# Output stage of a cross-attention and FP4 FFN layer: norm and packing by single query tiles, one shared identity

### Which function is being tuned?

```python
def _layernorm(x, axis=-1, eps=1e-05):
    ...
    return (x - m) / jnp.sqrt(v + eps)
def fp4_quant_dequant(x):
    # blocks of 16 along the last dim
    scale = jnp.maximum(jnp.max(jnp.abs(xb), axis=-1, keepdims=True) / 6.0, 1e-12)
    xn = xb / scale
    return _GRID[jnp.searchsorted(_MID, jnp.abs(xn))] * jnp.sign(xn) * scale
def fp4_linear(x, w):
    return jnp.einsum('bsk,nk->bsn', fp4_quant_dequant(x), fp4_quant_dequant(w))
def _L0_ffn_ref(x, w_gate, w_up, w_down):
    return fp4_linear(jax.nn.silu(fp4_linear(x, w_gate)) * fp4_linear(x, w_up), w_down)
x = x + _L0_xattn_ref(_layernorm(x), ctx, ctx, mask, Wq, bq, Wk, bk, Wv, bv, Wo, bo)   # 16 heads of 64
x = x + _L0_ffn_ref(_layernorm(x), w_gate, w_up, w_down)                                # 512 -> 1408 -> 512
```

### What does the change do?

In the output stage x is normed and packed tile by tile, each tile behind its own product, instead of in two pairs. GpSimd rounds tiles 0 to 2 and VectorE tile 3. One list orders turns, products, norms and the first gate, up and Silu steps for all three engines; product 1 comes ahead of weight items 2 and 3, product 3 and the first gate and up product ahead of the turns of the down weights, and the last weight items ahead of the turns of x tiles 2 and 3. GpSimd scales the first three weight items before it adds the bias of the output. A transpose bank of a down item is free for TensorE when ScalarE's second copy of it is done, not when GpSimd's low part is. The first stage makes one identity matrix, and all stages use it.

```diff
...
+    def wait_bank(self, pe, use):
+        before = use - len(self.tbank)
+        if before in self.by_copy:
+            pe.wait_ge(self.copied, sum(u in self.by_copy for u in range(before + 1)))
+        elif before >= 0:
+            pe.wait_ge(self.lo, self.lo_count(before))
...
-    uses = [("o", i) for i in range(6)] + [("w", n) for n in range(3)] + [("o", 6), ("o", 7)]
-    uses += [("w", n) for n in range(3, len(items))] + [("x", t) for t in range(XT)]
-    products_after = {("o", 3): (0,), ("w", 2): (1,), ("w", GU - 1): (2,), ("w", len(items) - 1): (3,)}
+    order = [("o", 0), ("o", 1), ("o", 2), ("o", 3), ("product", 0), ("o", 4), ("o", 5), ("w", 0), ("w", 1), ("norm", 0),
+             ("product", 1), ("w", 2), ("w", 3), ("o", 6), ("o", 7), ("norm", 1), ("product", 2), ("w", 4), ("w", 5),
+             ("x", 0), ("norm", 2), ("product", 3), ("gate", 0), ("x", 1), ("silu", 0), ("norm", 3), ("w", 6), ("w", 7),
+             ("gate", 1), ("silu", 1), ("w", 8), ("w", 9), ("x", 2), ("x", 3)]
+    assert GU == 6 and len(items) == 10
+    uses = [use for use in order if use[0] in ("o", "w", "x")]
...
-        xq = [o_all[:, i, :] for i in range(XT // PAIR)]
+        xq = [o_all[:, t, 0:DIM] for t in range(XT)]
+        turner.by_copy = {use for use, (kind, i) in enumerate(uses) if kind == "w" and i >= GU}
-        quant = Quantiser(m, nc, PAIR * DIM, quant_step, XT // PAIR)
+        quant = Quantiser(m, nc, DIM, quant_step, 2)
...
-            make_identity(nc, pool, ident, consts)
+            def add_bias(t):
+                nc.gpsimd.tensor_tensor(x1[:, t, :], x1[:, t, :], bo_all[:], ALU.add).then_inc(x_biased, 1)
+
+            def round_tile(t):
+                quant.round(pool, nc.gpsimd, xq[t], t % 2, slice(0, DIM), (t + 1) * QUANT_STEPS, pool_round, 2 * t,
+                            quantised[t])
+
+            def low_of_down(n):
+                pool.wait_ge(copied, n - GU + 1)
+                nc.gpsimd.tensor_tensor(turner.target(1, items[n]), down_copy(n), turner.target(0, items[n]).bitcast(F32),
+                                        ALU.subtract).then_inc(down_lo, 1)
+
+            for n in range(3):
+                turner.scale(pool, n, items[n])
             pool.wait_ge(bo_loaded, 16)
             pool.wait_ge(x_loaded, 16)
-            for t in range(XT):
-                nc.gpsimd.tensor_tensor(x1[:, t, :], x1[:, t, :], bo_all[:], ALU.add).then_inc(x_biased, 1)
-                if t == 0:
-                    for n in range(2):
-                        turner.scale(pool, n, items[n])
-            for n in range(2, len(items)):
+            add_bias(0)
+            add_bias(1)
+            for n in (3, 4):
                 turner.scale(pool, n, items[n])
-
-            pool.wait_ge(t_lo, uses.index(("w", GU)))
-            for n in range(GU, len(items)):
-                pool.wait_ge(copied, n - GU + 1)
-                nc.gpsimd.tensor_tensor(turner.target(1, items[n]), down_copy(n), turner.target(0, items[n]).bitcast(F32),
-                                        ALU.subtract).then_inc(t_lo, 1)
-
-            for b in range(XT // PAIR):
-                quant.round(pool, nc.gpsimd, xq[b], b, slice(DIM, PAIR * DIM), (b + 1) * QUANT_STEPS, pool_round, 2 * b,
-                            quantised[PAIR * b + 1])
+            add_bias(2)
+            add_bias(3)
+            turner.scale(pool, 5, items[5])
+            round_tile(0)
+            for n in (6, 7, 8):
+                turner.scale(pool, n, items[n])
+            round_tile(1)
+            round_tile(2)
+            low_of_down(6)
+            turner.scale(pool, 9, items[9])
+            for n in (7, 8, 9):
+                low_of_down(n)
 
...
             def turn(use, kind, i):
                 if kind == "x":
                     pe.wait_ge(quantised[i], 1)
-
-                    pe.wait_ge(t_lo, uses.index(("x", 0)))
-                if use >= TB:
-                    pe.wait_ge(t_lo, use - TB + 1)
+                turner.wait_bank(pe, use)
...
         @block.tensor
...
-            pe.wait_ge(consts, 2)
-            for use, (kind, i) in enumerate(uses):
+            for kind, i in order:
                 if kind == "w":
                     turner.turn(pe, i, items[i])
-                else:
-                    turn(use, kind, i)
-                for t in products_after.get((kind, i), ()):
-                    product(t)
-                if (kind, i) == ("x", Hidden.EARLY - 1):
-                    for t in range(Hidden.EARLY):
-                        gate_and_up(t)
+                elif kind in ("o", "x"):
+                    turn(use_of(kind, i), kind, i)
+                elif kind == "product":
+                    product(i)
+                elif kind == "gate":
+                    gate_and_up(i)
 
         @block.scalar
         def _(act):
...
+                elif kind == "norm":
+                    act.wait_ge(root_in, i + 1)
+                    nc.scalar.activation(rstd[i][:, 1, :], rstd[i][:, 0, :], ACT.Sqrt).then_inc(rooted, 1)
+                elif kind == "silu":
+                    act.wait_ge(first.gated_in, i + 1)
+                    nc.scalar.activation(first.silu[i][:, 0:WIDE], obank[2 * i][:, 0:WIDE], ACT.Silu
+                                         ).then_inc(first.gated, 1)
...
         @block.vector
         def _(dve):
-            def residual(b):
-
-                at = b * LN
-                for t in range(PAIR * b, PAIR * (b + 1)):
-                    dve.wait_ge(made, t + 1)
-                    dve.wait_ge(x_biased, t + 1)
-                    nc.vector.tensor_tensor(x1[:, t, :], obank[t][:], x1[:, t, :], ALU.add).then_inc(added, 1)
-                    dve.wait_ge(added, t + 1)
-                    nc.vector.bn_stats(stats[:, t, :], x1[:, t, :]).then_inc(ln_step, 1)
-
-            def norm(b):
-
-                at = b * LN
-                dve.wait_ge(ln_step, at + PAIR)
+            def norm(t):
+
+                at = t * LN
+                dve.wait_ge(made, t + 1)
+                dve.wait_ge(x_biased, t + 1)
+                nc.vector.tensor_tensor(x1[:, t, :], obank[t][:], x1[:, t, :], ALU.add).then_inc(added, 1)
+                dve.wait_ge(added, t + 1)
+                nc.vector.bn_stats(stats[:, t, :], x1[:, t, :]).then_inc(ln_step, 1)
+                dve.wait_ge(ln_step, at + 1)
                 nc.vector.memset(settle[:], 0.0).then_inc(ln_step, 1)
-                for t in range(PAIR * b, PAIR * (b + 1)):
-                    nc.vector.bn_aggr(mean_var[:, t, :], stats[:, t, :]).then_inc(ln_step, 1)
-                dve.wait_ge(ln_step, at + 2 * PAIR + 1)
-                nc.vector.tensor_scalar(rstd[b][:, 0, :], mean_var[:, PAIR * b:PAIR * (b + 1), 1], LN_EPS, None, ALU.add
-                                        ).then_inc(root_in, 1)
-                dve.wait_ge(root_in, b + 1)
-                dve.wait_ge(rooted, b + 1)
-                refine(dve, nc, rstd[b], ln_step, at + 2 * PAIR + 1)
-                for p in range(PAIR):
-                    t = PAIR * b + p
-                    nc.vector.tensor_scalar(xq[b][:, p * DIM:(p + 1) * DIM], x1[:, t, :], mean_var[:, t, 0:1],
-                                            rstd[b][:, 4, p:p + 1], ALU.subtract, ALU.mult).then_inc(ln_step, 1)
+                nc.vector.bn_aggr(mean_var[:, t, :], stats[:, t, :]).then_inc(ln_step, 1)
+                dve.wait_ge(ln_step, at + 3)
+                nc.vector.tensor_scalar(rstd[t][:, 0, :], mean_var[:, t, 1:2], LN_EPS, None, ALU.add).then_inc(root_in, 1)
+                dve.wait_ge(root_in, t + 1)
+                dve.wait_ge(rooted, t + 1)
+                refine(dve, nc, rstd[t], ln_step, at + 3)
+                nc.vector.tensor_scalar(xq[t], x1[:, t, :], mean_var[:, t, 0:1], rstd[t][:, 4, :], ALU.subtract, ALU.mult
+                                        ).then_inc(ln_step, 1)
                 dve.wait_ge(ln_step, at + LN)
-                quant.prepare(dve, xq[b], b, b * QUANT_STEPS)
-                quant.round(dve, nc.vector, xq[b], b, slice(0, DIM), (b + 1) * QUANT_STEPS, round_step, 2 * b,
-                            quantised[PAIR * b])
-
-            LN = 3 * PAIR + 6
-            for use, (kind, i) in enumerate(uses):
-                if use < WO_PARTS:
-                    rows = slice(use * WO_ROWS, (use + 1) * WO_ROWS)
-                    dve.wait_ge(w_hi, use + 1)
+                if t >= 1:
+                    dve.wait_ge(quant_step, t * QUANT_STEPS)
+                if t >= 2:
+
+                    dve.wait_ge(quantised[t - 2], 1)
+                quant.prepare(dve, xq[t], t % 2, t * QUANT_STEPS)
+                if t == XT - 1:
+                    quant.round(dve, nc.vector, xq[t], t % 2, slice(0, DIM), (t + 1) * QUANT_STEPS, round_step, 0,
+                                quantised[t])
+
+            for kind, i in order:
...
+                    if kind == "x" and i == 2:
+                        for t in range(Hidden.EARLY):
```

(176 more changed lines are left out.)

### What did one profiled run look like?

How to read it: one execution, slowest core, us unless ns; L and a number is a source line. 1 busy time by engine, 2 the same in 40 slices (tenths; PEclk the granted TensorE clock), 3 DMA queues, 4 the chain that set the end, 5 groups by cost and what they waited for, 6 DMA issues and landing times. The chain is left out here.

```text
span 722.1 us, 9708 instructions; the slowest of 8 cores (714.0 to 722.1 us)
## 1 busy us (share of the span) xinstructions
PE 640.2 (89%) x3151; PEld 527.7 (73%) x3151; DVE 554.2 (77%) x997; ACT 346.1 (48%) x632; POOL 436.2 (60%) x380
## 2 busy tenths in 40 slices
PE   5899599987935999999999999999996966799997
PEld 4798598866832577777777777777776755799996
DVE  2498598987756888888899888888745588977665
ACT  3423123242310578777887777777864321222221
POOL 1037465835361577778877777777855344766652
PEclk9999889999975899999999999999997987899999
DMA  8899998976569966666665666664302000000001
GB/s 231 226 215 216 277 235 224 351 259 232 185 193 222 185 148 145 146 143 124 132 148 126 138 138 132 138 135 106 90 29 74 1 0 1 0 1 1 1 1 59
DMA packets 63413, 97.62 MB, mean 135 GB/s; under 512 B 6017, under 2 KB 43010, under 8 KB 63362
## 3 DMA queue, kind: packets, MB, share of 16 engines
q1 hardware_dynamic: 61138, 88.34, 50.0%
q0 software_dynamic: 2224, 8.65, 4.6%
HBM read 64.92 MB, written 32.00 MB: 134 GB/s over the span
## 5 line engine op out<-in xcount | busy, mean ns | idle before, releaser
L666 POOL TENSOR_TENSOR att_acc<-att_acc,att_p_hi 128x512 f32<-128x512 f32 x157 | 202.0, 1286 | 42.0 <-ACT att_p_hi L828 23.6
L828 ACT ACTIVATE att_p_hi<-att_s_bank 128x512 fp32r<-128x512 f32 x208 | 125.2, 602 | 90.1 <-PE att_s_bank L736 85.2
L861 DVE TENSOR_TENSOR att_p_lo<-att_s_bank,att_p_hi 128x512 fp32r<-128x512 f32 x208 | 140.0, 673 | 11.3 <-ACT att_s_bank L830 10.7
L870 DVE TENSOR_REDUCE att_pmax<-att_c_bank 128x1 f32<-128x512 f32 x192 | 128.2, 672 | 7.2 <-PE att_c_bank L777 7.2
L830 ACT ACTIVATE att_s_bank<-att_s_bank 128x512 f32<-128x512 f32 x208 | 125.0, 601 | 0.0
L302 POOL TENSOR_TENSOR proj_a<-proj_a,proj_magic 128x1024 f32<-128x1024 f32 (+1 forms) x19 | 40.0, 2106 | 102.8 <-DVE proj_magic L472 102.8
L777 PE MATMUL att_c_bank<-att_key_b,att_query_c 128*128 128x512 f32 x192 | 81.8, 434 | 18.5 <-DMA att_query_c<-dram_q_parts 10.9
L735 PE MATMUL att_s_bank<-att_query_a,att_key_a 128*128 128x512 f32 x208 | 86.5, 416 | 6.8 <-DMA att_query_b<-att_nmax_rows 6.5
L736 PE MATMUL att_s_bank<-att_query_b,att_key_b 128*128 128x512 f32 x208 | 82.6, 397 | 0.0
L746 PE MATMUL att_o_bank<-att_p_hi,att_val 128*128 128x512 f32 x208 | 82.2, 395 | 0.0
L756 PE MATMUL att_l_bank<-att_p_lo,att_val 128*66 128x512 f32 x208 | 79.7, 395 | 0.0
(11 more groups left out here) (216 smaller groups left out, 1492.3 us busy)
## 6 DMA issues: line engine op xcount, KB each, us to landing
dram_v_parts<-proj_stage SPq DMA_DIRECT2D x26, 512.0 KB, 5.1
att_val<-dram_v_parts SPq DMA_DIRECT2D x16, 832.0 KB, 10.0
att_key_a<-dram_k_parts SPq DMA_DIRECT2D x32, 400.5 KB, 7.5
dram_k_parts<-proj_stage SPq DMA_DIRECT2D x24, 400.0 KB, 7.6
att_key_b<-dram_k_parts SPq DMA_DIRECT2D x16, 400.5 KB, 5.2
proj_a<-in_w_gate_up POOLq DMA_DIRECT2D x11, 512.0 KB, 10.2
dram_q_parts<-proj_stage SPq DMA_DIRECT2D x8, 512.0 KB, 2.8
att_query_a<-dram_q_parts SPq DMA_DIRECT2D x32, 128.0 KB, 7.4
```

Source lines behind the costliest of these rows:

```text
L666: nc.gpsimd.tensor_tensor(acc[h % 2][:], acc[h % 2][:], p_hi[e % HI_RING][:].bitcast(F32), ALU.add).then_inc(summed, 1)
L828: nc.scalar.activation(p_hi[e % HI_RING][:], s_bank[e % S_RING][:], ACT.Exp, scale=DH ** -0.5).then_inc(hi_made, 1)
L861: nc.vector.tensor_tensor(p_lo[e % LO_RING][:], s_bank[e % S_RING][:], p_hi[e % HI_RING][:].bitcast(F32), ALU.subtract).then_inc(lo_made, 1)
L870: nc.vector.tensor_reduce(pmax[h % 2][:, qt, c:c + 1], bank[:], AX.X, ALU.max).then_inc(c_freed, 1)
```

### How fast was the old version?

| | |
|---|---|
| time, median of 3 runs | 723.27 us (722.69 to 723.85) |
| the profiled execution: time | 723.91 us |
| its span on the slowest core (core 3) | 722.1 us |
| spans of the 8 cores | 714.0 to 722.1 us |
| granted TensorE clock, mean of each core | 0.941 to 0.950 |
| busy: TensorE, VectorE, ScalarE, GpSimd | 640.2, 554.2, 346.1, 436.2 us |
| output stage, from its first instruction to the FFN's | 543.0 to 608.6 us |

### What did the forecast say?

VectorE's serial chain, not TensorE, was taken to bound the output stage: 42.6 us of work ends it 10.7 us earlier, and the identity gives 0.8. Sum 11.5 us off, 711.8 us, range 708.5 to 716.5.

### What happened to the run time?

Run time went down by 1.2%.

The changed kernel takes 714.59 us (median, 713.98 to 715.57) against 723.1 us, a ratio of 0.9882 (95% interval 0.9865 to 0.9900): 8.5 us off, where 11.5 were forecast (711.8 from 723.27). The profiled execution took 714.67 us; its slowest core, core 6, has a span of 712.8 us and a mean granted clock of 0.950.

A forecast was written before the change was run, and what follows sets the result against it.

The forecast's parts named there:

- Main cause: Output stage: VectorE's serial chain sets its length; started behind product 0, beside products 1 to 3, it ends 10.7 us earlier.
- GpSimd's rounding: Output stage: GpSimd's three roundings, some 5 us each, fall beside VectorE's chain.
- Start: Output stage: VectorE is busy from its copies of o4 and o5 on, at 555.03 us.
- The 14 low parts: Output stage, VectorE's chain: 14 low parts at 0.65 to 0.69 us, 9.4 us in all.
- the last rounding: End of VectorE's chain: it rounds the last tile alone, about 3.5 us.
- multiplies and the last waits: End of VectorE's chain: the two FFN multiplies and waits, 2.5 us.
- The norms: Output stage, VectorE's chain: four norms, short instructions repeated for each tile, estimated at 6.8 us each, 27.2 in all.
- The whole chain: Output stage: VectorE's low parts, norms, last rounding, multiplies and waits in sequence, 42.6 us, ending near 597.6 instead of 608.27.
- the tail: End of VectorE's chain: rounding of the last tile, about 3.5 us, then FFN multiplies and waits, 2.5 us.
- its way to 725 us: Output stage: GpSimd collisions and ScalarE's switches stretch each norm from 6.8 to 10 us, chain gains 13 us; slower 0.04.
- the likeliest case: Whole kernel: norms at 6.8 us each, 11.5 us off, 711.8 us; faster 0.93.
- The identity: FFN's first product: it no longer stands 2.34 us behind the identity, mostly the stage's change over; 0.8 us counted.

### Why was the prediction right in direction and range, and which terms missed?

**Main cause, right.** The prediction said that VectorE's serial chain sets the length of the output stage and that the new order lets this chain begin behind product 0 and run beside products 1 to 3. The runs show it. The kernel went from 723.1 to 714.59 us, and the output stage, from the load of its bias to the FFN's first product, from 66.65 to 57.17 us on average over the cores. VectorE's waits there fell from 19.4 to 7.1 us on the slowest cores, while its busy time rose from 45.8 to 48.8 us. With the sequence of before put back on all engines and all else of the change kept, the stage took 65.65 us again and VectorE's waits 16.4 us, so 8.5 of its 9.5 us hang on the order. Which of the moves in it carries how much was not tried.

**GpSimd's rounding, right with a size.** The prediction put three roundings beside the chain, off it. With VectorE rounding all four tiles in the new order the stage took 61.71 us, 4.5 us more. In the old order this part was worth little: single tiles, GpSimd's rounding, the earlier release of the transpose banks and the shared identity together gave 1.0 us there, and TensorE waited 9.2 us for GpSimd's roundings. Here moving work off VectorE paid only in the order that let GpSimd do it beside VectorE's chain.

**Start, low parts and tail, right or too high.** VectorE's chain was to begin with its copies of the turned tiles o4 and o5, 12.0 us into the stage; it did (554.55 - 542.53). The 14 low parts, each the remainder that VectorE subtracts for a split operand, took 9.15 us (forecast 9.4), the last rounding 2.1 (3.5), multiplies and the last waits 1.7 (2.5).

**The norms, mis-sized.** Four norms were put at 6.8 us each, 27.2 in all. From the residual to the last packing step they took 7.57, 8.15, 6.86 and 10.26 us on the slowest core, 32.8 in all: 5.6 us more. The whole chain took 45.0 us (554.55 to 599.53) against 42.6 forecast; that it missed by no more is in part luck, since the tail was put 2.2 us too long. The third norm, in which no step is stretched, has the forecast length (6.86). The others meet GpSimd's scalings and low parts: steps of 0.16 to 0.18 us on small tiles take 0.76 to 0.99, and one of 0.69 takes 1.43. In the last norm, ScalarE's switches between root and Silu, 1.28 us each, add 0.6 (VectorE's wait for the root is 0.96 us instead of 0.34). The prediction had named these collisions as its way to 725 us and priced the likeliest case without more of them. That its 6.8 us fits an undisturbed norm is luck too: the first pair of the kernel before, from which it was taken, held stretched steps itself. Its two scaling steps took 2.11 us beside GpSimd, and 1.00 in the second pair:

```profile
575.49 2.11 DVE L1203 TENSOR_SCALAR kept_o_all<-kept_x,out_mean_var,out_rstd 128x512 f32<-128x512 f32 x2
...
594.73 1.00 DVE L1203 TENSOR_SCALAR kept_o_all<-kept_x,out_mean_var,out_rstd 128x512 f32<-128x512 f32 x2
```

That the collisions are the cause was shown for the last tile by moving them: with three of GpSimd's low parts held behind the packing of tile 3, two of its stretched steps fell from 0.90 and 1.43 to 0.18 and 0.69 us, two rounding steps grew from 0.69 to 1.36 and 1.37, and the stage won only 0.5 us; with the low parts held behind the rounding as well, all these steps were short, VectorE finished 1.7 us earlier, and the stage took 56.03 us. Two steps of that norm which met GpSimd work that was not moved stayed at 0.99 (0.16 elsewhere) and 1.02 to 1.03 us (0.55) in all three kernels. For the norms of tiles 0 and 1, 2.0 us of the 5.6, the collisions are read from the trace and were not moved.

Not every step is stretched. The multiply with two SBUF operands goes from 0.69 to 1.43 us and a tensor-scalar step over 32 columns from 0.18 to 0.90, while the reduction (0.69) and the low parts of turned tiles, which read one operand from PSUM (0.68 to 0.69), stayed. The Trainium skill, page "SBUF — State Buffer", section "Who interferes with whom", says that VectorE and GpSimd share one pair of ports as an exclusive lock, which concerns VectorE instructions with two SBUF inputs or in a two-port mode and leaves those with one SBUF input alone otherwise. The trace agrees for the multiply, the reduction and the low parts; whether the tensor-scalar step ran in a two-port mode no run here shows.

**The identity, too high and open.** 0.8 us was counted for it. In the kernel before, with nothing else changed, it moved the stage from 66.65 to 66.53 us and the time by a ratio of 0.9980 (0.9956 to 1.0004). The gap ahead of the FFN's first product did shrink, from 0.95 to 0.30 us, and VectorE's copies of o4 and o5 came 1.0 us earlier, but the first residual came 0.35 us later: GpSimd's bias adds wait for the load of x, which let the first begin 8.25 us into the stage instead of 7.46. This is read from the traces and was not tried by a run of its own; whether the loads came later by chance or with the identity stays open. In the changed kernel GpSimd begins the stage with three scalings, and VectorE's first low part of Wo takes 2.07 us beside them instead of 1.23.

**From stage to time.** The stage's 9.5 us is a mean over cores and lies within the interval of the time, 7.2 to 9.8 us off. The stages ahead of it ended 0.2 us later, and the FFN was 0.7 us shorter on average (109.3 against 110.1 us). That 0.7 us goes with the clock of single cores, told below, and is not credited to the change.

### What carries over to other kernels?

Where one engine runs a long serial chain, look for the gain in its waits before its work: here 12 us of waits went although the engine got 3 us more to do. When another engine is put beside such a chain, look in the trace for the steps that get longer beside it (here those with two operands in SBUF, and tensor-scalar steps), price them at the longer time, and move the helper's work to where the chain reads from PSUM. Moving it only one step back moved the collision, too.

### What did the runs show of the hardware?

The granted clock of TensorE fell in the FFN's first microseconds in both kernels (0.50 from 609.2 to 614 us on core 3 before), behind TensorE's idle time at the end of the output stage: in the changed kernel TensorE worked 0.94 of 7 us ahead of it, and then, at core 6:

```profile
599.80:604.00 4.20, 4.15 (x13) 4.09 (x14) 3.95 (x7) 0.00 (x0) 3.09 (x3) 0.50 0.01 4
...
616.00:622.00 6.00, 4.26 (x18) 3.96 (x19) 5.42 (x11) 0.93 (x3) 4.88 (x6) 0.77 0.00 0
```

A clock of 0.50 is the lower of its two levels, 1.2 GHz. The second fall, to 0.77 in that window, was not expected: it is there on core 6, where the FFN took 110.5 us, and not on core 3 of the same execution, which stood at 1.00 from 602 to 638 us and took 108.9 us. TensorE's work ahead of it does not tell the two apart: 4.93 of 6 us on core 6, 4.65 of 6 on core 3. Six of eight cores had the longer FFN before and two after. With three of GpSimd's low parts moved to the end of the stage and nothing else of the changed kernel touched it was six again, and with the old order and all else of the change it was one, so the number does not follow the change.
